# One weight combination made in its raw place, and one small f32 product cut into three fp32r products

## The edit

T4 of the first pair is made as T3 is: the raw quarter is loaded from the weight straight into the tile's `wraw` place (one tile earlier than that tile was loaded before), VectorE subtracts T2 in place three tiles ahead of the product, ScalarE splits it and stores it to DRAM for the later pairs. The separate load, the buffer in `sums` and the reload from DRAM for the first pair go away, with their semaphores `t4_in` and `t4_out`. For the values' product, Wvd (two halves of 128x1024) and each of the 16 slices of the values (128x512) are split into fp32r parts by ScalarE and VectorE in the last pair, and TensorE does high x high, high x low and low x high, one tile later than the single f32 matmul stood.

```diff
@@ -166,7 +166,6 @@
         sums = at(at_sums, "sums", [P, 2, 2, S])
-        t4_raw = sums[:, 0, :, :].rearrange("p a s -> p (a s)")
         a_sp = at(at_asp, "a_sp", [P, KT, 4, 2 * RANK], f32r)
...
@@ -182,6 +181,11 @@
         values_in = at(at_t + 20 * K, "values_in", [P, 2, SLOTS])
+
+        wvd_hi = at(at_t + 24 * K, "wvd_hi", [P, KT, VB], f32r)
+        wvd_lo = at(at_t + 12 * K, "wvd_lo", [P, KT, VB], f32r)
+        val_hi = [at(at_t + 4 * (i + 1) * K, f"val_hi{i}", [P, SLOTS], f32r) for i in range(2)]
+        val_lo = [at(at_t + 2 * i * K, f"val_lo{i}", [P, SLOTS], f32r) for i in range(2)]
         vw_sb = at(at_t + 24 * K, "vw_sb", [P, SLOTS])
...
@@ -371,7 +375,7 @@
         T2_AT = {13 + o: o for o in range(HT)}
-        T4_AT = {14 + 2 * o: o for o in range(HT)}
+        T4_AT = {M4 * HT - 3 + o: o for o in range(HT)}
         T3_AT = {M7 * HT - 3 + o: o for o in range(HT)}
...
@@ -380,7 +384,7 @@
                 continue
-            early = p == 0 and q == M7
+            early = p == 0 and q in (M7, M4)
             entries.append((g - 3 if early else g - 2, 0, "tile", g))
...
@@ -396,17 +400,17 @@
 
+        MADE = {M7: ("t3", T3), M4: ("t4", T4)}
 
...
             kind, g = entries[n][2:4]
-            return kind == "tile" and g < PAIR and tile_of(g)[1] == M7
+            return kind == "tile" and g < PAIR and tile_of(g)[1] in (M7, M4)
 
...
         def wait_all_stored(eng):
-            eng.wait_ge(t4_out, 16 * HT)
             for place in range(NWR):
...
@@ -489,6 +493,9 @@
 
+        def values_count(i):
+            return i + 1 + 1 + (i >= 4)
+
 
...
@@ -564,7 +571,7 @@
                         sp.wait_ge(wl_ready, og + 1)
-                        if p == 0 and q == M7:
+                        if p == 0 and q in (M7, M4):
                             wait_stored(sp, "tile", og)
...
@@ -587,7 +594,7 @@
                     p, q, o = tile_of(g)
-                    if q == M2:
+                    if q == M2 or (p == 0 and q == M4):
                         src = w[o, :, WT:2 * WT]
...
@@ -596,16 +603,10 @@
                             sp.wait_ge(t_moved[o], 32)
-                        elif p == 0:
-                            sp.wait_ge(t4_out, 16 * (o + 1))
                         else:
...
                     sp.dma_start(into, src).then_inc(done, 16)
-
-            def load_t4(o):
-                wait(sp, t4_out, 16 * o)
-                sp.dma_start(t4_raw, w[o, :, WT:2 * WT]).then_inc(t4_in, 16)
 
...
@@ -747,8 +748,6 @@
                     nx += 1
-                if g + 1 in T4_AT:
-                    load_t4(T4_AT[g + 1])
                 ahead = g + 1
...
@@ -764,7 +763,8 @@
                     i = VALUES_AT[g + 1]
-                    wait(sp, vslice_used, i - 1)
+                    if i >= 2:
+                        sp.wait_ge(vl_ready, values_count(i - 2))
                     sp.dma_start(values_in[:, i % 2, :], values_t[i]).then_inc(values_ready[i % 2], 16)
...
@@ -926,20 +926,16 @@
                     wait_w(act, "tile", g)
-                    if p == 0 and q == M7:
-                        act.wait_ge(t_ready, t_count("t3", o))
+                    if p == 0 and q in MADE:
+                        act.wait_ge(t_ready, t_count(MADE[q][0], o))
                     src = w_raw("tile", g)
                 to_hi(wsp[:, g % NW, 0, :], src).then_inc(wh_ready, 1)
-                if p == 0 and q == M7:
-                    act.dma_start(t_dram[T3, o], src).then_inc(t3_moved[W_PLACE["tile", g] % NWR], 16)
+                if p == 0 and q in MADE:
+                    act.dma_start(t_dram[MADE[q][1], o], src).then_inc(t3_moved[W_PLACE["tile", g] % NWR], 16)
 
...
                 act.dma_start(t_dram[T1, o], t_res[:, o, :]).then_inc(t_moved[o], 16)
-
-            def store_t4(o):
-                act.wait_ge(t_ready, t_count("t4", o))
-                act.dma_start(t_dram[T4, o], t4_raw).then_inc(t4_out, 16)
 
...
@@ -1005,6 +1001,18 @@
 
+            def wvd_split_hi(j):
+                act.wait_ge(wvd_in, 16)
+                kk = slice(j * HT, (j + 1) * HT)
+                to_hi(wvd_hi[:, kk, :], wvd_sb[:, kk, :]).then_inc(vh_ready, 1)
+
+            def values_split_hi(i):
+                act.wait_ge(values_ready[i % 2], 16 * (i // 2 + 1))
+                if i == 0:
+                    act.wait_ge(wl_ready, LAST + M7 * HT)
+                wait(act, vslice_used, i - 1)
+                to_hi(val_hi[i % 2][:], values_in[:, i % 2, :]).then_inc(vh_ready, 1)
+
             def values_copy():
...
@@ -1116,8 +1124,6 @@
                     square_and_store(g - 2)
-                if g - 1 in T4_AT:
-                    store_t4(T4_AT[g - 1])
                 if (q, o) in B_SPLIT:
...
@@ -1130,6 +1136,11 @@
                     store_t1(T1_AT[g - 1])
+                if g in VALUES_AT:
+                    i = VALUES_AT[g]
+                    if i % 4 == 0 and i < HT:
+                        wvd_split_hi(i // 4)
+                    values_split_hi(i)
                 if g == LAST + M5 * HT:
...
@@ -1346,13 +1357,8 @@
 
-            def make_t4(o):
-                dve.wait_ge(t4_in, 16 * (o + 1))
-                dve.wait_ge(t_ready, t_count("t2", o))
-                dve.tensor_tensor(t4_raw, t4_raw, t_res[:, o, :], SUB).then_inc(t_ready, 1)
-
-            def make_t3(o):
-                g = M7 * HT + o
+            def make_in_place(q, o):
+                g = q * HT + o
                 wait_w(dve, "tile", g)
...
@@ -1430,8 +1436,6 @@
                     wait(dve, fold_step, FOLD_STEPS * (seg - 1))
-                    if seg == 0:
-                        dve.wait_ge(t4_out, 16 * HT)
                     dve.tensor_copy(into, stage[:, n % NST, :, :]).then_inc(sum_ready, 1)
...
@@ -1451,6 +1455,16 @@
                 dve.tensor_reduce(part[:], blocks(turned(seg), 2 * TT * GROUPS), AX.X, ADD).then_inc(fold_step, 1)
+
+            def wvd_split_lo(j):
+                dve.wait_ge(vh_ready, (1, 6)[j])
+                kk = slice(j * HT, (j + 1) * HT)
+                lo(wvd_lo[:, kk, :], wvd_sb[:, kk, :], wvd_hi[:, kk, :]).then_inc(vl_ready, 1)
+
+            def values_split_lo(i):
+                dve.wait_ge(vh_ready, values_count(i))
+                wait(dve, vslice_used, i - 1)
+                lo(val_lo[i % 2][:], values_in[:, i % 2, :], val_hi[i % 2][:]).then_inc(vl_ready, 1)
 
...
@@ -1528,7 +1542,9 @@
                 if g in T3_AT:
-                    make_t3(T3_AT[g])
+                    make_in_place(M7, T3_AT[g])
+                if g in T4_AT:
+                    make_in_place(M4, T4_AT[g])
                 if (q, o) in B_SPLIT:
...
@@ -1541,6 +1557,11 @@
                     fold_sums(stats_at(p, q, o))
+                if g in VALUES_AT:
+                    i = VALUES_AT[g]
+                    if i % 4 == 0 and i < HT:
+                        wvd_split_lo(i // 4)
+                    values_split_lo(i)
                 if g == LAST + M5 * HT + 1:
...
@@ -1560,8 +1581,6 @@
                     finish(g - 1)
-                if g in T4_AT:
-                    make_t4(T4_AT[g])
             finish(TILES - 1)
...
@@ -1849,10 +1868,10 @@
             def values_pass(i):
-                if i == 0:
-                    pe.wait_ge(wvd_in, 16)
-                pe.wait_ge(values_ready[i % 2], 16 * (i // 2 + 1))
-                pe.matmul(set_a[:], wvd_sb[:, i, :], values_in[:, i % 2, :], start=(i == 0), stop=(i == KT - 1))\
+                pe.wait_ge(vl_ready, values_count(i))
+                pe.matmul(set_a[:], wvd_hi[:, i, :], val_hi[i % 2][:], start=(i == 0), stop=False)
+                pe.matmul(set_a[:], wvd_hi[:, i, :], val_lo[i % 2][:], start=False, stop=False)
+                pe.matmul(set_a[:], wvd_lo[:, i, :], val_hi[i % 2][:], start=False, stop=(i == KT - 1))\
                     .then_inc(vslice_used, 1)
...
@@ -1905,8 +1924,8 @@
                     if k == 3:
-                        if g in VALUES_AT:
-                            values_pass(VALUES_AT[g])
+                        if g - 1 in VALUES_AT:
+                            values_pass(VALUES_AT[g - 1])
                         if g == LAST + M5 * HT + 1:
```

More of the change, by code:

```diff
@@ L278, in bass_adaln_ffn @@
         vslice_used = sem("vslice_used")
+        vh_ready = sem("vh_ready")
+        vl_ready = sem("vl_ready")
         keys_in = sem("keys_in")
@@ L333, in bass_adaln_ffn @@
         pool6_ready = sem("pool6_ready")
-        t4_in = sem("t4_in")
-        t4_out = sem("t4_out")
         first_hi = sem("first_hi")
```

## The computation

```python
# x: (8, 512, 2048) f32; per batch row an adapter id of 6..15
h = x @ base_weight.T + base_bias + (x @ A[id].T) @ B[id].T    # 2048 x 2048, rank 16
query = h @ Wq.T
scores = (query @ Wr.T) @ (aux_keys @ Wr.T).T / sqrt(48) + log_rel
top = top_k(scores, 8)
wgt = softmax(query . aux_keys[top] / sqrt(64) + log_rel[top])
aux = (wgt @ aux_values[top]) @ Wvd.T @ Wvu.T     # aux_values (512, 2048), Wvd (128, 2048)
u = clip(0.5 * norm_var(h) + 2.5 * sigmoid(gelu(h @ Wu1.T + bu1) @ Wu2.T + bu2), 0, 5)
gate = sigmoid(gate_w1 * clip((u - 0.5) / 1.5, 0, 1) + gate_bias)   # 0 below 0.05
out = x + h + gate * aux
```

## Where the time went without the edit

| | |
|---|---|
| time, median of 3 | 1922.83 us (1919.9 to 1925.39) |
| profiled execution | 1922.93 us, span 1921.1 us, granted clock 0.999 |
| PE busy | 1903.1 us (99%), 8464 matmuls |
| DVE / ACT / POOL busy | 66% / 37% / 21% |
| chain that ended last | PE 89%, issue 4%, DVE 4% |
| main matmuls, L1896 to L1898 | 3 x 1792, mean 390 to 395 ns each |
| DVE low part of an `xop` slice, 128x512 | 881 ns |
| ACT high part of an `xop` slice, 128x512 | 617 ns |
| DVE low part of a `wsp` tile, 128x1024 | 1263 ns |
| ACT high part of a `wsp` tile, 128x1024 | 1060 ns |
| load of a `wraw` tile, 512 KB | 3.5 to 3.8 us to landing |

### Its profile

The page is one execution under the profiler, slowest core; times in us unless marked ns, Lnnn a source line. Parts: engine busy times, 40 slices in busy tenths (PEclk is TensorE's granted clock), DMA queues, the critical chain, the costliest instruction groups (busy, mean ns, idle before and its releaser), DMA issues.

```text
span 1921.1 us, 24555 instructions
## 1 busy us (share of the span) xinstructions
PE 1903.1 (99%) x8464; PEld 1549.0 (81%) x8464; DVE 1276.5 (66%) x1668; ACT 704.9 (37%) x1115; POOL 396.7 (21%) x275
## 2 busy tenths in 40 slices
PE   8999999999999999999999999999999999999998
PEld 6888888888888888888888877777878888888887
DVE  5796688565468746447874743677666677676576
ACT  4332334333233333224333322345444233233333
POOL 2210222020022202002211100220443322323332
PEclk9999999999999999999999999999999999999999
DMA  7878667451466744146754435666978777777797
GB/s 274 300 283 290 214 235 233 152 181 59 149 204 233 242 141 171 55 156 227 236 202 143 165 103 184 224 203 227 323 258 266 246 240 236 243 236 249 230 358 298
DMA packets 196784, 416.54 MB, mean 217 GB/s; under 512 B 26868, under 2 KB 28404, under 8 KB 196534
## 3 DMA queue, kind: packets, MB, share of 16 engines
q1 hardware_dynamic: 151158, 325.83, 51.4%
q10 hardware_dynamic: 45504, 89.15, 12.1%
HBM read 317.37 MB, written 97.52 MB: 216 GB/s over the span
## 4 chain that ended last, share of the span: by engine, by line
PE 89%; issue 4%; DVE 4%; ACT 1%; POOL 1%; DMA 1%; ACTq 0%; DVEq 0%; SPq 0%; POOLq 0%
PE bank L1896 19%; PE bank L1897 19%; PE bank L1898 19%; PE bank L1935 6%; PE bank L1936 6%; PE bank L1937 6%; PE bank L2055 1%; PE bank L2057 1%; PE bank L2056 1%; PE bank L1827 1%; PE bank L1839 1%; PE bank L1840 1%; PE bank L1953 1%; PE bank L1952 1%; PE bank L2020 1%
## 5 line engine op out<-in xcount | busy, mean ns | idle before, releaser
L1896 PE MATMUL bank<-xop,wsp 128*128 128x512 f32 x1792 | 707.8, 395 | 6.9 <-DVE wsp L1331 6.0
L1897 PE MATMUL bank<-xop,wsp 128*128 128x512 f32 x1792 | 700.0, 391 | 0.0
L1898 PE MATMUL bank<-xop,wsp 128*128 128x512 f32 x1792 | 699.1, 390 | 0.0
L1896 PEld LDWEIGHTS bank<-xop,wsp 128*128 128x128 f32 x1792 | 337.3, 188 | 89.4 <-DVE wsp L1331 6.0
L1897 PEld LDWEIGHTS bank<-xop,wsp 128*128 128x128 f32 x1792 | 337.5, 188 | 74.2 <-issue 3.8
L1898 PEld LDWEIGHTS bank<-xop,wsp 128*128 128x128 f32 x1792 | 337.0, 188 | 71.8
L909 ACT ACTIVATE wsp<-wraw 128x1024 fp32r<-128x1024 f32 x184 | 195.0, 1060 | 510.6 <-PE bank L1898 503.5
L1331 DVE TENSOR_TENSOR wsp<-wraw,wsp 128x1024 fp32r<-128x1024 f32 x184 | 232.4, 1263 | 161.0 <-ACT wsp L909 160.3
L891 POOL TENSOR_TENSOR r_h<-r_h,r_x 128x512 f32<-128x512 f32 x128 | 174.4, 1363 | 362.2 <-DMA r_h<-h_dram 327.4
L1935 PE MATMUL bank<-h_sp,wu 128*128 128x512 f32 x512 | 201.0, 393 | 1.4 <-DVE stage L1422 1.4
L1936 PE MATMUL bank<-h_sp,wu 128*128 128x512 f32 x512 | 200.2, 391 | 0.0
(11 more groups left out here) (180 smaller groups left out, 1923.8 us busy)
## 6 DMA issues: line engine op xcount, KB each, us to landing
xraw<-in_x SPq DMA_DIRECT2D x248, 256.0 KB, 4.1
wraw<-in_w SPq DMA_DIRECT2D x115, 512.0 KB, 3.8
wraw<-t_dram SPq DMA_DIRECT2D x88, 512.0 KB, 3.5
h_dram<-stage ACTq DMA_DIRECT2D x128, 256.0 KB, 2.6
hraw<-h_dram SPq DMA_DIRECT2D x128, 256.0 KB, 4.1
r_x<-in_x SPq DMA_DIRECT2D x128, 256.0 KB, 4.3
r_h<-h_dram SPq DMA_DIRECT2D x128, 256.0 KB, 3.5
out<-o_st ACTq DMA_DIRECT2D x96, 256.0 KB, 3.8
```

Of the source, the lines that this page charges most:

```text
L1896: pe.matmul(ps, wsp[:, slot, 0, f], x_hi(i), start=(k == 0), stop=False)
L1897: pe.matmul(ps, wsp[:, slot, 0, f], x_lo(i), start=False, stop=False)
L1898: last = pe.matmul(ps, wsp[:, slot, 1, f], x_hi(i), start=False, stop=(k == HT - 1))
```

## Timing with the edit

The kernel needs nearly the same time, 0.17% less.

| | before | after |
|---|---|---|
| time, median of 19 executions each | 1922.82 us | 1918.56 us |
| lowest to highest | 1916.91 to 1926.08 | 1915.05 to 1924.68 |
| ratio of the times | | 0.9983, 95% interval 0.9975 to 0.9991 |
| profiled execution, span | 1921.1 us | 1913.9 us |
| PE busy | 1903.1 us | 1898.0 us |

The kernel became 4.3 us faster by the medians; the interval makes it 1.7 to 4.8 us. The two profiled spans differ by 7.2 us, more than the medians do, so the traces hold a part that belongs to these two executions and not to the change.

The account below looks back on a forecast made before the run. TensorE, busy for 99% of the span, was taken to set the time. 1922.8 less 2.8 for the values' product and 0.9 for a wait gave 1919.1 us, with a range of 1915 to 1923.

Parts of the forecast that it names:

- the first term: Values' product, last pair: three fp32r matmuls hold TensorE 0.69 us instead of 0.86, saving 2.8 us over 16 slices.
- the second: First pair: TensorE's one wait of 0.9 us for a low part of x vanishes as T4's subtractions move later.
- TensorE sets the time: Whole kernel: TensorE is busy 99% of the span, so the change counts by TensorE time saved and waits removed or made.
- No wait from the new splits on VectorE and ScalarE: Last pair: splits cost VectorE about 0.9 us and ScalarE 0.6 per tile of some 6 us, neither near its limit.
- T4 made later takes away the wait of 0.9 us: First pair: subtractions leave a stretch with VectorE busy 46.91 of 50 us, so the wait of 0.9 us should vanish.
- No new wait in M7 and M4 of the first pair: M4's stretch, at 209 GB/s, has room for T4's stores; M7 ran the same chain at 290 GB/s without a wait.
- The feared 1 us per tile: M4: loads wait until a place's store has landed; 8 tiles each 1 us late would give 1927 us.

Follow-up runs that it names:

- T4 alone: Kernel before with T4 of the first pair made in place, the values' product still in f32: 1921.37 us, ratio 1.0001.
- values' product alone: Kernel before with the values' product in three fp32r matmuls and their splits, T4 made as before: 1918.74 us, ratio 0.9993.
- eight f32 repeats: Kernel before with each slice's f32 matmul of the values' product issued eight times in a row: 2019.19 us, ratio 1.0508.

## Review

### Why the prediction was right

**The time.** 1919.1 us was forecast, a gain of 3.7 us (2.8 for the values' product, 0.9 for a wait) that stays within 0.3%. 1918.56 us was measured, 4.3 us less than before (1.7 to 4.8 by the interval). That the two agree to 0.6 us is in part luck: the first term was 0.5 us too small, and the second can't be told from zero in the time of the whole kernel.

**TensorE sets the time: right.** It was busy for 99% of the span before and after. The main cause of the gain is that TensorE spends less time on the values' product, and this is the number that shows it. From the first matmul with the adapters' B to the first matmul with Wu1, less one wait for x, TensorE took 1269.9 us in each of the kernels with the f32 product (before, T4 alone, before with a held GpSimd sum) and 1266.6 us in each with three fp32r matmuls (after, values' product alone, after with the held sum). That is 3.3 us, in six traces without an exception to the tenth.

**The size of that term: 2.8 us forecast, 3.3 measured.** It was worked out as 0.86 us for an f32 product less 0.69 for three fp32r matmuls, 0.17 us in each of 16 slices; that makes 2.7 and not the 2.8 that was written. The three matmuls were right at 0.68 us. The f32 product was read from start to start up to the second main matmul behind it, 0.86 us, and repeated eight times in a row it did cost 0.856 each. Alone between fp32r matmuls it cost more: 3.3 / 16 = 0.21 us over the three, so 0.89. The tiles of M7 show it. Two slices' products began 6.35 us apart before (1148.49 and 1154.84 us) and 6.12 after (1146.10 and 1152.22); in M4's tiles it was 6.57 and 6.37. These are rows of the kernel before:

```profile
...
1148.49 1.02 PE L1855 MATMUL bank<-values_in,wvd_sb 128*128 128x512 f32 x2
1148.94 0.80 PE L1896 MATMUL bank<-xop,wsp 128*128 128x512 f32 x1
1149.58 0.40 PE L1897 MATMUL bank<-xop,wsp 128*128 128x512 f32 x1
...
1154.84 1.02 PE L1855 MATMUL bank<-values_in,wvd_sb 128*128 128x512 f32 x2
...
```

The matmuls behind the f32 one still start 0.23 to 0.24 us apart for a while, and the span of one tile catches this where a short reading misses it. The Trainium skill, in "FP8 and Floating Point Precision", section TensorE Precision Notes, says that true FP32 takes four passes through the array. The traces agree: 0.856 us is four times 0.214, and three fp32r matmuls take 0.680, three times 0.227.

**No wait from the new splits on VectorE and ScalarE: right.** A slice's low part took VectorE 0.68 us and its high part ScalarE 0.62, Wvd's halves 1.2 and 1.0. VectorE was busy for 16.64 of 30 us from 1130 us on (12.22 before), and TensorE had no wait there.

**T4 made later takes away the wait of 0.9 us: the step that was too sure.** TensorE waited once in M6 of the first pair for a low part of x that VectorE wrote late, and the forecast was that this wait would vanish when T4's subtractions moved out of VectorE's busiest stretch. In the changed kernel the wait was gone, but with T4 alone in place it was 1.0 us. The four kernels with the old T4 waited 0.9, 3.1, 1.9 and 1.0 us, the four with the new one 0.0, 1.0, 0.4 and 0.3; the means are 1.7 and 0.4. The 3.1 us stands in the trace where TensorE reached this part earliest (68.4 us at the first matmul with B, 69.3 to 70.4 in the others), so a part of the spread is only how far ahead TensorE was. The traces suggest, and one trace of each kernel doesn't prove, that with the subtractions out of the way the wait is shorter and not surely none. In the trace with T4 alone two VectorE instructions ran beside GpSimd's sums of x just ahead of the wait and took 2.32 and 1.98 us where 1.21 is usual. By the time of the whole kernel T4 alone can't be told from no change, 1921.37 against 1920.25 us (ratio 0.9990 to 1.0011).

**No new wait in M7 and M4 of the first pair: right.** The stretch that took T4's stores moved 294 GB/s at a DMA share of 0.83, up from 209 at 0.61, and TensorE was busy for all of it. The feared 1 us per tile, from places that can be loaded only after their store has landed, did not come.

**What wasn't forecast, and isn't the main cause.** The two profiled spans differ by 7.2 us, not 4.3. Of the rest, 2.3 us lie in the last stage, where the code is the same. In the profiled execution of the kernel before, one VectorE low part ran beside a GpSimd sum and took 1.68 us instead of 0.68; TensorE waited 1.86 us for it and then ran at a granted clock of 0.52 for 3 us. With that one sum held back the kernel before took 1920.14 us, a ratio of 0.9990 to 1.0009 to itself without it, and the changed kernel with the same hold took 1917.49. So most of the gain stays without the collision. It isn't the whole scatter of that stage either: with the values' product alone there was no collision, and yet it took 580.7 us from the first matmul with Wu1 to the end, against 580.2 before. The three profiled kernels with the f32 product and no held sum all met the collision, and the three with three matmuls did not, so a share of it in the 4.3 us isn't excluded. How often each kernel meets it in its executions was not measured.

### What to carry to other kernels

Where TensorE is busy all the time, an f32 matmul among fp32r ones is worth cutting into three if the two other engines have room for the splits: here 0.21 us per 128x128x512 product. Read the price of such an odd instruction from a whole period of the loop, not from its own records. When two traces differ by more than the medians, mark a stretch that holds the change by the same two instructions in each, take the waits out of it, and compare that. Here it gave a figure that six traces repeated to 0.1 us, while single executions of one kernel scattered by 9 us.

### What the runs showed of the hardware

- VectorE instructions with two inputs in SBUF that started while GpSimd summed two SBUF tiles took longer, by nearly what was left of the sum. With 1.14 and 1.13 us of it left two of 512 columns took 1.68 and 1.67 us instead of 0.68, and with 1.24, 0.91 and 0.56 us left three of 1024 columns took 2.32, 1.98 and 1.65 instead of 1.21. (Spans on GpSimd are rough.) Which instruction is hit is decided by tenths of a microsecond. The Trainium skill, "SBUF — State Buffer", section Who interferes with whom, says that a VectorE instruction with two SBUF inputs contends with a GpSimd instruction that reads SBUF. The traces agree, since with the sum begun after `qa` that took 0.68 us.
- After a wait of 1.86 us, which followed query matmuls 0.23 us apart and two tiny ones, TensorE's clock was granted at 0.52 for 3 us, which is mostly the 1.2 GHz level of its two (1.2 and 2.4 GHz). After a wait of 0.82 us at the same place it stayed at 1.00. The length of the wait alone doesn't decide it: in the first pair, between dense main matmuls, the clock stayed at 1.00 after waits of 3.1 us (values' product alone) and 1.9 us (eight f32 repeats).
- An f32 matmul of 128x128 by 512 costs 0.856 us in a row of its kind and 0.89 us alone among fp32r matmuls; three fp32r matmuls cost 0.680 us.
